# One tile of each turn of a graph layer is fetched row by row from SyncE's queue in place of a GpSimd gather

## The edit

In layer 0, position `u = 1` of each turn gathers 7 tiles instead of 8. The 128 rows of its last tile come by 128 transfers of one row of 256 bytes, issued on SyncE's queue. Their source indices lie in one partition (`row_src`, loaded once at the start from a second, transposed copy of `src`), are loaded into registers 16 at a time, and each register gives the address of a row of `x`. The 8 chunks of 16 are spread over the positions of SyncE's loop by `ROW_STEPS`: two ahead of the loads of `u = 1`, one ahead of those of 2, two at 3, one each at 4, 5 and 6. Ahead of the first chunk SyncE waits until the relu has freed `gat[:, 1]`; VectorE's add of `u = 1` waits for all 128 rows. `sum1` becomes the first 65 partitions of a tile of 128, of which partition 96 holds `row_src`. Layer 1 is as before.

```diff
+ROWS_OF = 1
+CHUNK = 16
+ROW_STEPS = (1, 1, 2, 3, 3, 4, 5, 6)
...
-        sum1 = sb("sum1", [D + 1, COLS])
+        nodes1 = sb("nodes1", [P, COLS])
+        sum1 = nodes1[0:D + 1]
+        row_src = nodes1[WIN:WIN + 1, 0:TURNS * P].bitcast(I32)
...
+        def tiles_gathered(table, u):
+            return TILES - 1 if table is x and u == ROWS_OF else TILES
...
         def _(sp):
-            def load_groups0(k):
+            sp.dma_start(row_src.rearrange("o (t e) -> o t e", t=TURNS),
+                         src_row.rearrange("o (t u j p) -> o t u j p", u=RING, j=TILES, p=P)[:, :, ROWS_OF, TILES - 1, :]
+                         ).then_inc(row_src_in, 16)
+
+            def fetch_rows(t, part, when):
+                first = part * CHUNK
+                nodes = [sp.alloc_register(f"row_{when}_{first + e}") for e in range(CHUNK)]
+                sp.load(nodes, row_src[:, bass.ds(t * P + first, CHUNK)])
+                for e, node in enumerate(nodes):
+                    row = sp.snap(node, donate=True, min_val=0, max_val=N - 1)
+                    sp.dma_start(gat[first + e:first + e + 1, ROWS_OF, (TILES - 1) * D:], x[bass.ds(row, 1), :]
+                                 ).then_inc(row_fetched, 16)
+
+            def load_groups0(k, when):
                 with sp.Fori(0, TURNS) as t:
                     m = turn_no(sp, k, t)
                     for u in range(RING):
+                        if u == ROWS_OF:
+                            sp.wait_ge(row_src_in, 16)
+                            sp.wait_ge(msg_made[u], m)
+                            carry_wait(sp)
+                        for part, step in enumerate(ROW_STEPS):
+                            if step == u:
+                                fetch_rows(t, part, when)
                         sp.wait_ge(added[u], m)
                         sp.dma_start(idx[:, u, :], src_v(t, u)).then_inc(idx_in[u], 16)
                         sp.dma_start(attr[:, u, :], ea_v(t, u)).then_inc(attr_in[u], 16)
...
-                        gather_group(table, turn_no(pool, k, t), u, TILES)
+                        gather_group(table, turn_no(pool, k, t), u, tiles_gathered(table, u))
...
                     dve.wait_ge(gathered[u], m * (16 * TILES))
+                    if u == ROWS_OF:
+                        dve.wait_ge(row_fetched, m * (16 * P))
                     dve.wait_ge(attr_up[u], m)
```

More of the change, by code:

```diff
@@ L25 @@
 I32 = mybir.dt.int32
+U16 = mybir.dt.uint16
 ALU = mybir.AluOpType
@@ L52 @@
 STEPS = 5
+ROWS_OF = 1
+CHUNK = 16
+ROW_STEPS = (1, 1, 2, 3, 3, 4, 5, 6)
+assert len(ROW_STEPS) * CHUNK == P and min(ROW_STEPS) >= ROWS_OF
 assert HALF <= P and N < N_PAD and COLS % ZERO_COLS == 0 and TURNS < 2 ** STEPS and BATCHES <= WIN
@@ L59, in last_user, with build @@
     return (u - 2, m + 1) if u >= 2 else (RING - 1 - (RING - 1 - u) % 2, m)
-def build(nc, x, src, dst, dst_row, ea, ew, W, b, eps, W1, b1, W2, b2, out):
+def build(nc, x, src, src_row, dst, dst_row, ea, ew, W, b, eps, W1, b1, W2, b2, out):
     ctx = ExitStack()
@@ L160, in build @@
         rows_in = sem("rows_in")
+        row_src_in = sem("row_src_in")
+        row_fetched = sem("row_fetched")
         dst_in = sem("dst_in")
@@ L308, in load_groups0 @@
                         sp.dma_start(attr[:, u, :], ea_v(t, u)).then_inc(attr_in[u], 16)
-            load_groups0(0)
+            load_groups0(0, "first")
             n_pass = passes(sp)
@@ L314, in _ @@
                 with sp.Fori(1, n_pass) as k:
-                    load_groups0(k)
+                    load_groups0(k, "later")
                 carry_wait(sp)
@@ L367, in gather_pass @@
                     for u in range(RING):
-                        gather_group(table, turn_no(pool, k, t), u, TILES)
+                        gather_group(table, turn_no(pool, k, t), u, tiles_gathered(table, u))
                 m = turn_no(pool, k, TURNS - 1)
                 for u in range(RING - 1):
-                    gather_group(table, m, u, TILES)
+                    gather_group(table, m, u, tiles_gathered(table, u))
                 gather_group(table, m, RING - 1, LAST_TILES)
@@ L408, in _ @@
             act.dma_start(B_dram[N_PAD:COLS, :], zeros[0:WIN, 0:D]).then_inc(stored, 16)
-            act.dma_start(sum1.ap().rearrange("p (r c) -> p r c", c=ZERO_COLS),
+            act.dma_start(sum1.rearrange("p (r c) -> p r c", c=ZERO_COLS),
                           zeros[0:D + 1, :].unsqueeze(1).to_broadcast([D + 1, COLS // ZERO_COLS, ZERO_COLS])
@@ L792 @@
         "src": edges_padded(src),
+        "src_row": edge_rows(src),
         "dst": edges_padded(dst, N),
```

## The program it belongs to

```python
# layer 0
msg = relu(x[src] + edge_attr)
agg = segment_sum(msg, dst, num_segments=x.shape[0])
h   = (1.0 + eps) * x + agg
x   = layernorm(x + relu(h @ W.T + b))
# layer 1
m   = relu(concat([x[src], x[dst], e], axis=1) @ W1 + b1) @ W2 + b2
x   = layernorm(x + segment_sum(m, dst))
```

## The kernel as it stood

| what | value |
|---|---|
| time, median of 3 runs | 3986.37 us (3983.66 to 3986.41) |
| the profiled execution: time / span | 3988.05 / 3986.2 us |
| GpSimd busy | 2952.1 us (74%), 3134 instructions |
| TensorE matmul / VectorE / ScalarE busy | 2041.6 / 887.8 / 818.3 us |
| the chain that ended last, by engine | POOL 62%; issue 22%; PE 5%; DMA 3%; DVE 2%; ACT 2% |
| GpSimd's waits for indices / for the relu | 30.2 us (24 times) / 5.5 us (once) |
| the add of layer 0, mean of one | 692 ns |
| the relu, mean of one | 628 ns |
| `B_win` transfer of 24 KB, issue to landing | 1.7 us median |

### One profiled run, no edit

How to read it: one execution, slowest core, us unless ns; L and a number is a source line. 1 busy time by engine, 2 the same in 40 slices (tenths; PEclk the granted TensorE clock), 3 DMA queues, 4 the chain that set the end, 5 groups by cost and what they waited for, 6 DMA issues and landing times.

```text
span 3986.2 us, 40689 instructions
## 1 busy us (share of the span) xinstructions
PE 2041.6 (51%) x10593; PEld 1713.1 (43%) x10594; DVE 887.8 (22%) x1904; ACT 818.3 (21%) x925; POOL 2952.1 (74%) x3134
## 2 busy tenths in 40 slices
PE   2544444444444444445455555654655555565565
PEld 1323333333333333333355555654545555465454
DVE  2212122122212221222212121222122122212222
ACT  0101011011101110111133232332323333322232
POOL 6777777777777777777577777777777777777775
PEclk9666666666666666566555566565655655655565
DMA  8222222222222222222132222222322322222232
GB/s 139 66 53 62 53 62 62 55 60 62 59 56 62 62 62 53 62 57 67 30 82 69 69 73 69 73 69 69 78 69 69 78 71 72 69 73 73 63 79 55
DMA packets 269079, 265.99 MB, mean 67 GB/s; under 512 B 161939, under 2 KB 172691, under 8 KB 269067
## 3 DMA queue, kind: packets, MB, share of 16 engines
q0 software_dynamic: 100032, 102.63, 13.3%
q1 hardware_dynamic: 128968, 135.74, 12.0%
q10 hardware_dynamic: 40067, 27.49, 2.9%
HBM read 246.21 MB, written 12.87 MB: 65 GB/s over the span
## 4 chain that ended last, share of the span: by engine, by line
POOL 62%; issue 22%; PE 5%; DMA 3%; DVE 2%; ACT 2%; ACTq 2%; DVEq 1%; POOLq 1%; SPq 0%
POOL gat L360 62%; PE z_ps L562 2%; PE sum_ps L501 1%; PE z_ps L508 1%; DMA idx<-in_src 1%; ACTq L397 1%; DMA gat<-A_dram,idx 1%; DMA sum<-zeros 1%; DVE hT L758 1%; ACT L454 1%; ACT attr L454 0%; ACT attr L457 0%; DVE x_b L689 0%; DVE stats L676 0%; POOLq L264 0%
## 5 line engine op out<-in xcount | busy, mean ns | idle before, releaser
L360 POOL DMA_INDIRECT gat<-A_dram,idx x1563 | 1474.8, 944 | 524.0 <-issue 500.9
L360 POOL DMA_INDIRECT gat<-in_x,idx x1563 | 1476.3, 945 | 488.2 <-issue 475.7
L501 PE MATMUL sum_ps<-hot,msg 128*64 128x96 f32 (+1 forms) x6272 | 1009.8, 347 | 1470.0 <-ACT msg L417 1469.9
L501 PEld LDWEIGHTS sum_ps<-hot,msg 128*64 128x64 f32 (+1 forms) x6272 | 908.2, 211 | 1696.3 <-ACT msg L417 1671.4
L417 ACT ACTIVATE msg<-gat 128x512 f32<-128x512 f32 x392 | 244.9, 628 | 2290.4 <-DVE gat L699 1251.3
L562 PE MATMUL z_ps<-B_win,attr 97*128 97x64 f32 x3136 | 581.4, 366 | 197.0 <-ACT attr L457 196.3
L562 PEld LDWEIGHTS z_ps<-B_win,attr 97*128 97x128 f32 x3136 | 568.9, 281 | 211.9 <-issue 187.6
L742 DVE TENSOR_TENSOR gat<-z_ps,gat 128x512 f32<-128x512 f32 x196 | 135.6, 692 | 1246.3 <-DMA gat<-A_dram,idx 1084.8
L647 DVE TENSOR_TENSOR hot<-dst_rel,wide_ps 128x768 f32<-128x768 f32 x392 | 368.8, 947 | 101.8 <-issue 75.8
L699 DVE TENSOR_TENSOR gat<-z_ps,gat 128x512 f32<-128x512 f32 x196 | 135.6, 692 | 1136.9 <-DMA gat<-in_x,idx 1093.6
L517 PE MATMUL z_ps<-attr,ident 128*128 128x512 f32 x392 | 312.0, 904 | 30.4 <-issue 30.3
(11 more groups left out here) (67 smaller groups left out, 424.9 us busy)
## 6 DMA issues: line engine op xcount, KB each, us to landing
attr<-in_dst_row SPq DMA_DIRECT2D x196, 384.0 KB, 3.4
attr<-in_ea SPq DMA_DIRECT2D x196, 256.0 KB, 2.6
gat<-in_x,idx POOLq DMA_INDIRECT x1563
gat<-A_dram,idx POOLq DMA_INDIRECT x1563
idx<-in_src SPq DMA_DIRECT2D x392, 4.0 KB
B_win<-B_dram SPq DMA_DIRECT2D x196, 24.0 KB, 1.7
sum<-zeros ACTq DMA_DIRECT2D x1, 3209.4 KB
sum<-zeros ACTq DMA_DIRECT2D x1, 3160.0 KB
```

Of the source, the lines that this page charges most:

```text
L360: pool.indirect_dma_start(out=gat[:, u, j * D:(j + 1) * D], out_offset=None, in_=table[:, :], in_offset=bass.IndirectOffsetOnAxis(ap=idx[: ...
L501: mm = pe.matmul(sum_ps[u % 2][0:rows, 0:WIN], msg[:, u, j, 0:rows], hot[:, u, j, :], start=(j == 0), stop=(j == TILES - 1))
```

## Forecast, written ahead of the run

The prediction took GpSimd's gathers to bound layer 0, with SyncE's 68 us just inside the turn: 3986 - 35 (28 gathers fewer) + 12 (start) = 3963 us, range 3946 to 4120 us.

## Measured

Run time went up by 5.0%.

The kernel takes 4184.73 us after the change, against 3985.97 us before (medians on the same chip): a ratio of 1.0499, 95% interval 1.0481 to 1.0517. It is 5% slower. The profiled execution has a span of 4178.05 us, 191.8 us above the 3986.22 us of before.

A forecast was written before the change was run, and what follows sets the result against it.

The forecast's parts named there:

- What bounds the kernel: Layer 0: GpSimd's gathers, 1.249 us each, set the pace; 28 fewer save 35.0 us if SyncE keeps up.
- The price of a row and of a register load: SyncE's queue, layer 0: 0.40 us a row, 51.2 us for 128; at most 1.2 us a register load, 9.5 us for eight.
- The sum of the turn: SyncE's work in a layer 0 turn: 68 us together, just inside the turn, so GpSimd keeps the lead with nearly no margin.
- the loop through the buffer: Layer 0: SyncE's rows start once the previous turn's relu frees the buffer; the add waits for the last row; 68 us.
- five pairs of ordinary loads: SyncE's loads in between the row work of a layer 0 turn: 4.5 us.
- landing, add and relu: Part of the layer 0 loop: the rows' landing, the add and the relu, about 3 us a turn.
- The start: First groups of layer 0: slow SyncE issues and 32 rows ahead of indices idle GpSimd 0 to 28 us; 12 taken.
- The way to the other side: Layer 0: a row takes 0.47 us, the loop 77 us, each turn 7 us longer, end near 4200 us; slower 0.33.

## Review

### Why the prediction was wrong: SyncE's own stream takes 75.8 us a turn, not 68

**The main cause.** In layer 0 SyncE became the slowest engine. Its stream of 128 row transfers, 8 register loads and 7 pairs of ordinary loads takes 75.8 us a turn without a wait in it, so the indices of the next groups come late and GpSimd, which needed 69.9 us before and would now need 68.7, waits for them (270.6 us in total, 30.2 before). 26 turns of 75.8 in place of 69.9 us make 152 us and the first turn 32 us; the span grew by 191.8 us, and the other 8 us lie in the last turn and the hand-over to layer 1. With all gathers put back and the rows sent to a buffer that no other engine reads or waits for, the kernel still took 4176 us. With 64 transfers of two rows in place of 128 of one (half of these rows are not those that the indices name, so this serves for the timing alone) it took 3961.6 us.

**What bounds the kernel: right.** The prediction said that GpSimd's gathers set the pace at 1.249 us each and that one less is worth 1.2 us a turn. Wherever SyncE kept up (64 transfers of two rows, row numbers fixed in the program, or the last 16 rows in one transfer) the turn was 68.7 us, as it had said.

**The price of a row and of a register load: nearly right.** The prediction took 0.40 us for a row; the rows follow each other at 0.41 us: 0.23 us for the issue and two register instructions with their gaps ahead of it. It took at most 1.2 us for a load with its arithmetic; a load of 16 registers takes 1.14 us, with what surrounds it 1.25 us. Together they make 2 us of the miss in the turn, more than the 1.7 us that the forecast left between 68.2 and 69.9 us.

**The sum of the turn: the step that failed.** The prediction had 68 us and so "just inside the turn". It drew the loop through the buffer, with five pairs of ordinary loads and 3 us of landing, add and relu. Even that path is longer than it said: in one turn of the changed kernel it runs from 1016.22 us, the first register load, to 1089.06 us, the end of the relu, which is 72.8 us and already above the 69.9 us of GpSimd's turn. And it is not what closes the turn. SyncE's stream is itself the loop: it issues all seven pairs, jumps back, and in that turn comes to ask for the buffer 3.2 us after the relu has freed it.

| us a turn | predicted | measured |
|---|---|---|
| 128 rows | 51.2 | 128 x 0.412 = 52.7 |
| 8 register loads | 9.5 | 8 x 1.25 = 10.0 |
| pairs of ordinary loads, about 1.1 each | five: 4.5 | seven: 7.7 |
| landing, add and relu | 3 | not in the loop: 0 |
| jump back and stops in the stream | not in the sum | 3.2 + 3 x 0.35 = 4.3 |
| small pieces | | about 1 |
| sum | 68.2 | 75.8 |

**The jump back: the term that was missing.** Behind the branch at the end of the loop SyncE stands for 3.2 us a turn, and at three more places for 0.35 us with no semaphore to wait for. Both are there with a body of 446 instructions (the change) and of 397 (the last 16 rows in one transfer), and neither with one of 254 (two rows a transfer) or 174 (fixed row numbers), where 0.20 us pass behind the branch. With 446 instructions the queue of instruction reads moves 148 packets in all, five of 8,192 bytes in every later turn; with 254 instructions it moves 12, before the change 9. The reads stand where SyncE does: in every later turn the first starts 1.4 to 1.8 us behind the branch, and the last three start 1.0 to 1.4 us behind the beginnings of the three stops, which lie 128 instructions apart. So the body no longer stays in the engine and is read anew each turn. The Trainium skill, page "Runtime: NRT & Kernel Launch", section "Instruction fetch mechanics", has it that a taken branch to code that is not in the current window of two pages must fetch that page before it goes on, and stalls. The trace agrees in kind, with 3.2 us for it. The same section of the Trainium skill gives most engines room for 512 instructions, refilled in blocks of 256. The trace has reads and stops at every 128 instructions, and a body of 397 that did not stay; here the measurement decides. Where the body begins was not varied, so the length from which it is read anew is known only to lie between 254 and 397. Without these 4.3 us the turn would come to 71.5 us, an estimate from the table: still more than the 69.9 us of before.

**The start: too small.** The prediction took 12 us out of 0 to 28. It was 32 us, so 20 of the 222 us by which the forecast missed lie here. While ScalarE's queue clears the sums, SyncE's issues are slow (32 rows in 27.84 and in 29.60 us, against 14.71 us later), and the indices of the second and of the fourth group stand behind 32 rows each. That the clears make the issues slow is read from their times alone: no run left a clear out. The start alone decides smaller cases: with the last 16 rows of the tile fetched in one transfer the turn fell to 68.7 us, and the kernel still took 3985.4 us, level with before, because the first turn gave back 32.5 us.

**The way to the other side: the right size by another route.** The prediction named 77 us a turn and 4200 us as the strongest counter-case, through a row of 0.47 us. The time came out there by luck: the row took 0.41 us, and the missing microseconds were the jump, the stops and two pairs of loads. The stated range ended at 4120 us, short of this counter-case.

### What to carry to other kernels

Work moved from a bound engine to an idle queue is paid for in that queue's instructions, so add up its whole period (every issue, register load, ordinary load and the loop's jump) and compare it with the period of the engine that leads: 128 issues of 0.41 us were 70% of a turn, and a sum that is level within 2 us is no margin: here a miss of 11% in the turn, with 20 us more at the start, turned a forecast gain of 23 us into a loss of 199. SyncE's loop body, as it grew, was read anew in every round from some length on (between 254 and 397 instructions), so where the data allow fewer, larger transfers, these pay twice: fewer issues and a shorter body. And what is put in front of the first loads of a pipeline is paid at the start, where an issue of one row took about 2 us here.

### What the runs showed of the hardware

- A one-row transfer of 256 bytes costs SyncE 0.295 us with a fixed address and 0.41 us with one from a register. One of two rows takes about the same, 0.42 us.
- A load of 16 registers from one partition takes 1.14 us, one of 8 registers 0.69 us.
- The jump back in a loop of 397 to 447 instructions on SyncE costs 3.0 to 3.2 us (medians of three kernels), in one of 174 to 254 only 0.20 us. With the long bodies the instructions are read again in every round, in five reads of 8,192 bytes, and SyncE also stops for 0.35 us at every 128th instruction.
- While a clear of 3.2 MB is under way on ScalarE's queue, a one-row transfer of SyncE can take about 2 us to issue: with fixed row numbers 16 of them took 19.92 us between 49 and 69 us.
